# Four states' lower product read from an in-place scan in PSUM instead of five read from SBUF

## The diff under test

States whose lower product VectorE makes are now 4, 9, 13 and 15. For 4, 9 and 13 the upper half is scanned first and the lower half second, in place into the PSUM banks that hold the broadcast; the product reads PSUM, and is issued after the first scan of the next state. For state 15 both halves go to PSUM, the lower one into the other state's banks. A broadcast into banks from which such a product reads waits for that product.

```diff
-        BY_POOL = (0, 1, 2, 4, 5, 6, 8, 9, 10, 12, 13)
+        BY_POOL = tuple(n for n in range(NS) if n not in (4, 9, 13, 15))
+        IB = [PS[:, 2 * q:2 + 2 * q, :].rearrange("p b n -> p (b n)")[:, 0:NT] for q in range(2)]
+        HALF_OF = [(0, 1) if n in BY_POOL or n == NS - 1 else (1, 0) for n in range(NS)]
...
-                pool.wait_ge(scanned, 2 * n + 2)
+                pool.wait_ge(scanned, 2 * n + 1 + HALF_OF[n].index(1))
...
+            def own_product(n, scans):
+                rows_landed(dve, n)
+                dve.wait_ge(scanned, scans)
+                dve.wait_ge(hc_used, n - 2)
+                nc.vector.tensor_tensor(hc[:, n % 3, :], IB[n % 2 if n < NS - 1 else 0], cb[:, n % CROWS, :],
+                                        ALU.mult).then_inc(hc_ready, 1)
+
             for n in range(1, NS):
                 dve.wait_ge(ib_mm, n + 2)
-                for c in range(2):
-                    k = 2 * n + c
+                for at, c in enumerate(HALF_OF[n]):
+                    k = 2 * n + at
                     dve.wait_ge(barA_ready, k + 1)
-                    if n >= STATES and c:
-                        dve.wait_ge(hcp_ready, n - STATES + 1)
-                    elif n >= STATES:
-                        low_product(dve, n - STATES)
-                    nc.vector.tensor_tensor_scan(hs[:, n % STATES, c, :], barA[:, k % BA, :], IB[n % 2], 0.0, ALU.mult, ALU.add).then_inc(scanned, 1)
-                    if n not in BY_POOL and c == (n < NS - 1):
-                        rows_landed(dve, n)
-                        dve.wait_ge(scanned, 2 * n + 1)
-                        if n >= 3:
-                            dve.wait_ge(hc_used, n - 2)
-                        nc.vector.tensor_tensor(hc[:, n % 3, :], hs[:, n % STATES, 0, :], cb[:, n % CROWS, :],
-                                                ALU.mult).then_inc(hc_ready, 1)
+                    if n == NS - 1:
+                        to = IB[c]
+                        dve.wait_ge(scanned, k)
+                    elif n in BY_POOL or c:
+                        to = hs[:, n % STATES, c, :]
+                        if n >= STATES and c:
+                            dve.wait_ge(hcp_ready, n - STATES + 1)
+                        elif n >= STATES:
+                            low_product(dve, n - STATES)
+                    else:
+                        to = IB[n % 2]
+                    nc.vector.tensor_tensor_scan(to, barA[:, k % BA, :], IB[n % 2], 0.0, ALU.mult, ALU.add).then_inc(scanned, 1)
+                    if at == 0 and n - 1 > 0 and n - 1 not in BY_POOL:
+                        own_product(n - 1, 2 * n)
+                    if at == 0 and n == NS - 1:
+                        own_product(n, 2 * n + 1)
             dve.wait_ge(scanned, 2 * NS)
             dve.wait_ge(upper_used, NS - 3)
             for x in (slice(c0, c0 + width) for c0, width in YT_PARTS):
-                nc.vector.tensor_tensor(hc[:, 3 + (NS - 1) % 3, x], hs[:, (NS - 1) % STATES, 1, x], cb[:, (NS - 1) % CROWS, x],
+                nc.vector.tensor_tensor(hc[:, 3 + (NS - 1) % 3, x], IB[1][:, x], cb[:, (NS - 1) % CROWS, x],
                                         ALU.mult).then_inc(hc_ready, 1)
...
             for n in range(4, NS):
                 add_low(n - 4)
                 add_up(n - 4)
                 pe.wait_ge(scanned, 2 * n - 2)
-                broadcast(2 * (n % 2), inp3, n, ib_mm)
+                if n - 2 not in BY_POOL:
+                    low_product(pe, n - 2)
+                broadcast(inp3, n)
```

More of the change, by code:

```diff
@@ L1371, in _ @@
                 scan_half(c, 1)
-            IB = [PS[:, 2 * q:2 + 2 * q, :].rearrange("p b n -> p (b n)")[:, 0:NT] for q in range(2)]
+            def own_product(n, scans):
[4 more added lines that the diff above has]
+                                        ALU.mult).then_inc(hc_ready, 1)
             for n in range(1, NS):
@@ L2035, in y_rows, with broadcast @@
                 return last
-            def broadcast(bank, row, n, done, row_of=sel):
-                mm(PS[:, bank, 0:512], row_of[:, n, :], row[:, 0:512], start=True, stop=True)
-                mm(PS[:, bank + 1, 0:NT - 512], row_of[:, n, :], row[:, 512:NT], start=True, stop=True).then_inc(done, 1)
+            def broadcast(row, n, row_of=sel):
+                mm(IB[n % 2][:, 0:512], row_of[:, n, :], row[:, 0:512], start=True, stop=True)
+                mm(IB[n % 2][:, 512:NT], row_of[:, n, :], row[:, 512:NT], start=True, stop=True).then_inc(ib_mm, 1)
             def add_low(n):
@@ L2055, in _ @@
             pe.wait_ge(du_ready, 3)
-            broadcast(2, inpT, 1, ib_mm, sel_f)
+            broadcast(inpT, 1, sel_f)
             keep_busy(7, 2)
@@ L2060, in _ @@
             pe.wait_ge(scanned, 2)
-            broadcast(0, inpT, 2, ib_mm, sel_f)
+            broadcast(inpT, 2, sel_f)
             add_to_yT(du[:, 1, :], 1, start=True)
@@ L2065, in _ @@
             pe.wait_ge(inp_part, 3)
-            broadcast(2, inp3, 3, ib_mm)
+            broadcast(inp3, 3)
             add_h(1)
```

## The program it belongs to

```python
def step(h, inp):
    dtt, ut, bt, ct = inp
    dA = dtt[:, :, None] * A
    barA = jnp.exp(dA)
    inp_term = jnp.einsum('bdn,bn,bd->bn', dA, bt, ut)
    h = barA * h + inp_term[:, None, :]
    y = jnp.einsum('bdn,bn->bd', h, ct) + Dp * ut
    return (h, y)
_, ys = jax.lax.scan(step, h0, (dt_tm, u_tm, B_tm, C_tm))
```

## The kernel as it stood

| | us |
|---|---|
| median of 3 runs | 412.59 |
| lowest to highest | 410.36 to 413.54 |
| span of the profiled execution (its own time: 412.1) | 412.1 |
| TensorE busy | 391.0 (95%) |
| VectorE busy | 255.9 (62%) |
| GpSimd busy | 158.6 (38%) |
| ScalarE busy | 141.5 (34%) |

### Its profile

How to read it: one execution, slowest core, us unless ns; L and a number is a source line. 1 busy time by engine, 2 the same in 40 slices (tenths; PEclk the granted TensorE clock), 3 DMA queues, 4 the chain that set the end, 5 groups by cost and what they waited for, 6 DMA issues and landing times. The chain is left out here.

```text
span 412.1 us, 8286 instructions
## 1 busy us (share of the span) xinstructions
PE 391.0 (95%) x2735; PEld 301.4 (73%) x2735; DVE 255.9 (62%) x637; ACT 141.5 (34%) x361; POOL 158.6 (38%) x130
## 2 busy tenths in 40 slices
PE   8899998879999999999999999969999999999994
PEld 5575656666778999999986566546657787788873
DVE  0748977786674111112257899997788766565646
ACT  1050047875422112211124985543501133233320
POOL 3006835451026410000362079973000157765550
PEclk9999999999899999999999999998999999999999
DMA  7765069001018978886234034430103678878564
GB/s 252 200 178 179 0 193 371 3 2 34 30 48 287 390 236 299 285 268 225 64 105 161 22 134 128 117 98 0 60 2 92 201 226 223 234 201 200 104 156 127
DMA packets 32481, 63.23 MB, mean 153 GB/s; under 512 B 6367, under 2 KB 20110, under 8 KB 30142
## 3 DMA queue, kind: packets, MB, share of 16 engines
q1 hardware_dynamic: 26877, 51.49, 38.5%
q0 software_dynamic: 5280, 11.03, 11.5%
q10 hardware_dynamic: 288, 0.26, 0.2%
HBM read 50.14 MB, written 12.63 MB: 152 GB/s over the span
## 5 line engine op out<-in xcount | busy, mean ns | idle before, releaser
L2110 PE MATMUL PS<-xT,w1s 128*128 128x384 f32 (+2 forms) x192 | 53.0, 417 | 0.3 <-DMA w1s<-in_w 0.3
L2110 PEld LDWEIGHTS PS<-xT,w1s 128*128 128x128 f32 x192 | 33.1, 190 | 12.4 <-DMA w1s<-in_w 0.7
L681 POOL DMA_INDIRECT scratch<-xg,idx_nxt x18 | 17.9, 997 | 61.1 <-DVE idx_nxt L1554 40.9
L2020 PE MATMUL PS<-scratch,ident 128*128 128x384 f32 (+1 forms) x136 | 39.5, 434 | 0.7 <-POOL scratch L672 0.7
L1382 DVE TENSOR_TENSOR_SCAN scratch<-scratch,PS 128x592 f32<-128x592 f32 x30 | 38.9, 1360 | 0.0
L1957 PE MATMUL PS<-scratch,w0dn 128*128 128x144 f32 (+1 forms) x256 | 37.0, 298 | 0.0
L1946 PE MATMUL PS<-scratch,w0up 128*128 128x144 f32 (+1 forms) x256 | 36.7, 296 | 0.0
L1946 PEld LDWEIGHTS PS<-scratch,w0up 128*128 128x128 f32 x256 | 34.7, 190 | 0.4 <-DVE scratch L1264 0.4
L1957 PEld LDWEIGHTS PS<-scratch,w0dn 128*128 128x128 f32 x256 | 34.7, 190 | 0.2
L838 ACT ACTIVATE scratch<-PS 128x288 f32<-128x288 f32 (+1 forms) x32 | 13.8, 430 | 60.7 <-PE PS L1946 60.7
L2020 PEld LDWEIGHTS PS<-scratch,ident 128*128 128x128 f32 x136 | 24.8, 196 | 12.9 <-POOL scratch L672 1.4
(11 more groups left out here) (345 smaller groups left out, 761.1 us busy)
## 6 DMA issues: line engine op xcount, KB each, us to landing
w0dn<-in_w0dn SPq DMA_DIRECT2D x9, 1024.0 KB, 5.6
w0up<-in_w0up SPq DMA_DIRECT2D x9, 1024.0 KB, 6.3
w0dn<-in_w SPq DMA_DIRECT2D x16, 384.0 KB, 3.9
scratch<-rows_c SPq DMA_DIRECT2D x14, 296.0 KB, 3.3
w1s<-in_w SPq DMA_DIRECT2D x14, 256.0 KB, 3.5
by_expert<-zeros SPq DMA_DIRECT2D x1, 1920.0 KB, 11.3
w1s<-in_w SPq DMA_DIRECT2D x14, 128.0 KB, 4.1
w0up<-in_patchesT SPq DMA_DIRECT2D x6, 296.0 KB, 4.4
```

Source lines behind the costliest of these rows:

```text
L2020: last = mm(PS[:, 4 + 2 * c + p, 0:width], ident[:, :], src[:, c0:c0 + width], start=start, stop=True, skip_group_check=True)
L2110: last = mm(PS[:, (2 * n if bank is None else bank) + j, 0:width], w1s[:, s, w:w + F1], xT[:, c, c0:c0 + width], start=c == 0, stop=c == 1)
```

## Forecast, written ahead of the run

VectorE and TensorE run almost level, and VectorE's own products set the end: 13 scans of 1.29 us and two products of 0.77 us end at 277.2. Of 3.4 us gained, 1.9 reach the end: 410.7 us, range 408.6 to 412.8.

## Measured

The kernel needs nearly the same time, 0.43% less.

| | before | after |
|---|---|---|
| median of 21 runs, us | 412.49 | 410.70 |
| lowest to highest, us | 410.36 to 415.27 | 408.99 to 415.69 |
| ratio after/before (95% interval) | | 0.9957 (0.9938 to 0.9977) |
| span of the profiled execution, us | 412.1 | 409.2 |
| VectorE busy, us | 255.9 | 251.7 |

The change is faster by 0.4%, which is 1.8 us between the medians.

The account below looks back on a forecast made before the run.

Parts of the forecast that it names:

- A product with one operand in PSUM takes 0.77 us even beside GpSimd: VectorE's own products: about 0.77 us each from PSUM, against 1.57 and 3.00 us from SBUF beside GpSimd.
- the slower outcome of 414.5 us: PSUM products still wait for GpSimd; gated broadcasts hold VectorE four times 1.3 us, less the hole; chance of slower 0.05.
- GpSimd keeps up with 27 products: GpSimd gets 27 products for 26, at about 1.44 us each, and keeps up.
- The swapped order costs the first such state 0.8 us: The first state with swapped halves waits some 0.8 us for GpSimd's upper product.
- VectorE gains 3.4 us: VectorE gains 3.4 us by the end of its scans and products, of which only 1.9 reach the end.
- The last broadcast waits for the product of state 13: The product of state 13 ends at 277.2; the last broadcast then lets the final matmuls begin near 277.8.
- a backlog that stays, of 8.73 us: TensorE's final 32 matmuls, the sums of four states, still take 8.73 us after the last broadcast.
- What follows the stage moves with its end: Routing and experts hang on the end of the final matmuls and move with it.
- TensorE's hole of 3.00 us: TensorE idle 3.00 us during VectorE's 3.00 us product, then eight matmuls in 3.20 us instead of some 2.2.
- The forecast of 1.9 us: The part of VectorE's 3.4 us gain said to reach the end, past TensorE's backlog.
- the start that it gave the changed kernel (277.8): TensorE's final 32 matmuls begin near 277.8 with the change, instead of 279.74.

## Afterwards

### Why the prediction was right in its time, and where its sum was not

The main cause of the measured gain: VectorE's products no longer wait for GpSimd's. Beside a busy GpSimd they took 0.75 us with one operand in PSUM, and 1.43 to 4.99 us with both in SBUF. With the products of states 4, 9 and 13 put back to SBUF and their order, their number and the broadcast's wait kept, the stage lasted 54.11 us instead of 48.61, counted from VectorE's first half scan to the transposes behind TensorE's last sums; the kernel took 416.16 us, 1.0111 of the kernel before's time in the same comparison, where the change took 0.9957 in its own. With VectorE's five old states kept and four of their products read from PSUM, the kernel took 0.9964 of the time before, so it isn't the product fewer. How much of the 1.8 us between the medians this makes in one execution is not shown, as the last step below tells.

The forecast of 410.7 us is what was measured, but not every step of its sum held:

- **A product with one operand in PSUM takes 0.77 us even beside GpSimd.** Right: 0.75 us, with GpSimd's products at 1.44 to 1.50 us beside them. The Trainium skill bears on this: by its page "SBUF — State Buffer", section "Who interferes with whom", a VectorE instruction with two SBUF inputs contends with a GpSimd instruction that reads SBUF, for a port pair under an exclusive lock, and one with at most one SBUF input, outside VectorE's two-port modes, does not. The traces agree: 0.75 us against 1.43 us and more. So the slower outcome of 414.5 us that the prediction weighed, in which products from PSUM still wait, did not come; its price was also taken for four broadcasts that wait, where the program has three.
- **GpSimd keeps up with 27 products.** Right: it runs from 241.75 to 279.65 us nearly without a gap, and no wait of VectorE is put down to it.
- **The swapped order costs the first such state 0.8 us, waiting for GpSimd's upper product.** The size was right (0.76 us), the cause was not the last to come: GpSimd's product ended at 247.42, the state's broadcast at 247.51, and the scan began at 247.56.
- **VectorE gains 3.4 us.** Right against the trace of before from which it was worked out: its last scan starts 43.77 us after its first half scan instead of 47.19. Against two further traces of before (45.68 and 45.74) it gains 1.9 to 2.0 us.
- **The last broadcast waits for the product of state 13.** Right, and shown: with that product issued one scan earlier, TensorE's idle time before the broadcast fell from 1.45 to 0.38 us and the stage ended 1.0 us earlier.
- **TensorE's last 32 matmuls, the sums of the last four states, are a backlog that stays, of 8.73 us.** Right in kind, 0.5 us too long: 8.21 us. The 8.73 us came from the trace where they began at a lowered clock; two other traces of before had 8.38 us.
- **What follows the stage moves with its end.** Right: from the transposes to the end of the span lay 123.7 to 124.8 us in every trace of every kernel here.
- **TensorE's hole of 3.00 us, its idle time at VectorE's third own product, and the slower matmuls behind it stand in what is gained.** This is the step that failed. The sum took the start of the last 32 matmuls of before, 279.74 us, from the one trace that lay open then, as that of every execution. Two more traces of the kernel before had a third product of 1.60 and 1.59 us and holes as long, and began the last 32 matmuls 40.70 and 40.76 us after the first half scan, where the first trace had 43.15 and the changed kernel has 40.57. Against the first trace the stage is shorter by 3.1 us, not 1.9; against the other two by 0.3 to 0.4 us.

So the gain per execution is not one number. VectorE reaches its last scan 1.9 us sooner than in the two later traces of before, but the last 32 matmuls begin only 0.1 to 0.2 us sooner: the wait which the change puts on the last broadcast takes most of it back, 1.0 us by the kernel that issues the product one scan earlier. Where VectorE loses to two GpSimd products in a row, as in the first trace, the change saves about 3 us. That the median moved by 1.8 us would fit a mixture of the two, but this is not shown: how often the long wait comes was not measured, and a second comparison gave 0.9984 with an interval (0.9954 to 1.0014) that holds 1. The forecast of 1.9 us met the median in part by chance. The start that it took for before was that of one trace of three; the start that it gave the changed kernel (277.8) was 0.6 us too late, counted from the first half scan (41.2 against 40.57); and its matmuls were 0.5 us too long.

### What to carry to other kernels

Where GpSimd multiplies back to back, give VectorE's elementwise products an operand in PSUM: a product with both operands in SBUF may wait for one GpSimd product or for several. When a buffer that frees at a scan is made to free at a later product, look at what waits for the buffer: here that wait took back most of what the faster products gave, and issuing the product directly behind its scan ended the stage 1.0 us sooner. And before a hole of one trace goes into a sum, ask whether its two sides could have met otherwise, and take a second trace of the same kernel: here it had a hole of 1.60 us for the first one's 3.00.

### What the runs showed of the hardware

A VectorE product with both operands in SBUF lost to GpSimd several times over. In the kernel with the products put back to SBUF one lasted 4.99 us, across all that GpSimd had ready, and ended 0.63 us after GpSimd fell idle. The other way round, a GpSimd product that began during a VectorE product from SBUF of 0.75 us took 1.83 us instead of 1.44.

TensorE's clock fell behind the two longest holes of this stage and not behind the shorter ones. Two stretches of the kernel with the products from SBUF, two of the kernel before (first trace), and one of the kernel with five states follow. The columns are the stretch, its length, the busy time and instructions of TensorE's matmuls, its weight loads, VectorE, ScalarE and GpSimd, the granted clock as a share of full speed, the DMA share and GB/s.

```profile
252.00:257.00 5.00, 0.39 (x2) 0.15 (x3) 5.00 (x2) 0.36 (x1) 3.83 (x3) 0.70 0.35 91
257.00:260.00 3.00, 3.00 (x8) 2.07 (x7) 3.00 (x3) 1.55 (x2) 1.89 (x2) 0.50 0.29 101
```

```profile
276.00:280.20 4.20, 4.20 (x13) 2.74 (x14) 4.20 (x4) 3.18 (x4) 4.20 (x4) 0.66 0.04 13
280.20:288.50 8.30, 8.30 (x34) 5.97 (x34) 5.71 (x7) 1.66 (x5) 2.07 (x2) 0.97 0.00 0
```

```profile
235.00:240.00 5.00, 5.00 (x14) 2.43 (x14) 4.85 (x6) 4.84 (x8) 2.62 (x2) 0.69 0.39 129
```

After 4.68 us of idle time the clock was 0.50, the lower level of 1.2 GHz, and eight matmuls took 4.09 us; after 3.00 us of idle time it was 0.66 on the mean of the next 4.2 us and eight took 3.20 us. After the changed kernel's holes of 1.61 and 1.45 us, and the 1.60 us hole of before, it stayed at 1.00, and where eight followed they took 2.23 us. So the longest hole cost TensorE some 1.9 us more than its own length (4.09 - 2.23). A long hole is not the only thing that a fall was seen behind: with five states the clock was 0.69 on the mean from 235 to 240 us, though TensorE had been busy for 4.84 of the 5 us before and was busy throughout.
